# Attention that starts after two of eight projection groups, with projections as pairs of 64-column matmuls

**Profile.** The page is one execution under the profiler, slowest core; times in us unless marked ns, Lnnn a source line. Parts: engine busy times, 40 slices in busy tenths (PEclk is TensorE's granted clock), DMA queues, the critical chain, the costliest instruction groups (busy, mean ns, idle before and its releaser), DMA issues. The chain is left out here.

```text
span 2505.6 us, 39942 instructions; the slowest of 8 cores (2489.1 to 2505.6 us)
## 1 busy us (share of the span) xinstructions
PE 2124.2 (85%) x11648; PEld 750.5 (30%) x11648; DVE 1952.9 (78%) x2660; ACT 1521.5 (61%) x1904; POOL 221.8 (9%) x236
## 2 busy tenths in 40 slices
PE   3589999999998399989999999998652899999998
PEld 1232222222222134432222222222110444444444
DVE  4759999999999278759999977773545788888886
ACT  1249999999999144448888888888111333333333
POOL 1000000000000000000000000000212222222222
PEclk9799999999999799999999999999775999999999
DMA  9360222012100922122334323241887000000000
GB/s 177 105 126 1 42 42 42 21 22 42 34 1 1 122 80 77 67 85 83 104 110 110 108 78 78 67 107 54 186 190 170 1 35 35 35 35 26 26 35 26
DMA packets 158353, 174.47 MB, mean 70 GB/s; under 512 B 116256, under 2 KB 120352, under 8 KB 158000
## 3 DMA queue, kind: packets, MB, share of 16 engines
q1 hardware_dynamic: 118816, 148.84, 21.3%
q0 software_dynamic: 39328, 23.08, 6.9%
HBM read 124.58 MB, written 44.70 MB: 68 GB/s over the span
## 5 line engine op out<-in xcount | busy, mean ns | idle before, releaser
L548 DVE TENSOR_TENSOR a_msk<-a_psS,a_emask 128x1024 f32<-128x1024 f32 x512 | 593.6, 1216 | 26.5 <-PE a_psS L708 21.6
L635 ACT ACTIVATE a_ebf<-a_msk 128x1024 bf16<-128x1024 f32 x512 | 532.3, 1053 | 41.2 <-DVE a_msk L548 13.3
L640 ACT ACTIVATE a_ebf<-a_psS 128x1024 bf16<-128x1024 f32 x512 | 505.5, 1028 | 78.9 <-PE a_psS L708 75.8
L707 PE MATMUL a_psS<-a_qb,a_kb 64*128 64x512 bf16 x1024 | 394.1, 385 | 71.9 <-ACT a_ebf L640 41.8
L718 PE MATMUL a_pA<-a_ebf,c_v_all 128*64 128x512 bf16 x1024 | 413.4, 404 | 17.5 <-ACT a_ebf L635 17.0
L719 PE MATMUL a_pA<-a_ebf,c_v_all 128*64 128x512 bf16 x1024 | 414.7, 405 | 0.0
L708 PE MATMUL a_psS<-a_qb,a_kb 64*128 64x512 bf16 x1024 | 397.3, 388 | 0.0
L724 PE MATMUL a_pB<-a_ebf,c_ones 128*64 128x512 bf16 x1024 | 391.8, 383 | 0.0
L723 PE MATMUL a_pB<-a_ebf,c_ones 128*64 128x512 bf16 x1024 | 389.6, 380 | 0.8 <-ACT a_lsum L624 0.2
L679 PE MATMUL a_pj<-c_u_fm,c_wqk 128*128 128x512 bf16 x960 | 325.9, 387 | 11.2 <-DVE a_kb L532 4.2
L707 PEld LDWEIGHTS a_psS<-a_qb,a_kb 64*128 64x128 bf16 x1024 | 94.7, 93 | 491.8 <-issue 491.8
(11 more groups left out here) (155 smaller groups left out, 3021.8 us busy)
## 6 DMA issues: line engine op xcount, KB each, us to landing
xs<-r_xt SPq DMA_DIRECT2D x32, 512.0 KB, 3.4
a_emask<-a_gtab SPq DMA_DIRECT2D x16, 992.0 KB, 9.1
p_wch<-f_wg SPq DMA_DIRECT2D x22, 512.0 KB, 4.7
p_wch<-f_wu SPq DMA_DIRECT2D x22, 512.0 KB, 4.9
p_wch<-f_wd SPq DMA_DIRECT2D x32, 352.0 KB, 3.8
r_xt<-x SPq DMA_DIRECT2D x16, 512.0 KB, 4.1
r_xt<-xs SPq DMA_DIRECT2D x16, 512.0 KB, 4.0
f_xt<-xs SPq DMA_DIRECT2D x16, 512.0 KB, 3.3
```

The source lines that it names most:

```text
L548: v.tensor_tensor(m3, p3, e3, ALU.mult).then_inc(mk, 1)
L635: s.activation(out=ebf[g % NE][:], in_=msk[g % NM][:], func=AF.Exp).then_inc(ex, 1)
L640: s.activation(out=ebf[g % NE][:], in_=psS[g % 2][:], func=AF.Exp, scale=np.float32(0.125)).then_inc(ex, 1)
L707: pe.matmul(psS[g % 2][:, 0:512], k[0:64, ksl], q[0:64, qsl], start=True, stop=True, tile_position=(0, 0))
```

**Timings so far.**

| what | value |
|---|---|
| time, median of 3 runs | 2498.96 us (2497.66 to 2668.22) |
| profiled execution, its own time | 2507.13 us |
| its span, slowest core (core 4) | 2505.6 us; all cores 2489.1 to 2505.6 us |
| TensorE matmul busy | 2124.2 us (85%), x11648 |
| VectorE busy | 1952.9 us (78%) |
| ScalarE busy | 1521.5 us (61%) |
| GpSimd busy | 221.8 us (9%) |
| projection matmuls (L679, into `pj`) | x960, 387 ns mean of one |
| first score matmul of layer 0, of layer 1 | at 169.39 us, at 1103.09 us |

**Task.**

```python
# layer 0
x = x + attn0(layernorm(x))          # scores * decay mask, softmax, P @ V, @ Wo.T
x = x + ffn0(layernorm(x))           # FP6 block quantisation, one 1024 x 1024 matmul
# layer 1
x = x + attn1(layernorm(x))          # plain softmax attention, residual and layer norm inside
x = x + ffn1(layernorm(x))           # FP4 block quantisation of x and w; gate, up, down (2816)

def attention(x):                    # per layer
    q, k, v = proj(Wq, bq), proj(Wk, bk), proj(Wv, bv)
    s = einsum('bhqd,bhkd->bhqk', q, k) / 8          # layer 0: s = s * decay_mask[None]
    return einsum('bhqk,bhkd->bhqd', softmax(s), v)
```

**Modification.** The attention's serial start makes two groups instead of eight. Group 2 is made in steps 0 and 1 (four matmuls each), groups 3 to 6 in steps 2 to 17 (two a step), group 7 in steps 20 to 23 (two a step), and the groups from 8 on from step 24 on, by `PROJECT_AT` as before, so that they end at step 471 instead of 447. Each projection matmul of 128 columns is written as two of 64 columns on the two column halves of the array, with the same moving data. The copies of ScalarE and VectorE move accordingly. Semaphores of the layer norm's statistics and of the q and k weights are shared between stages.

```diff
     def pqk(i):
-        return pA[1] if i < 8 and i % 2 else pj
+        return pA[1] if i == 1 else pj
+
+    def projecting(g):
+        if g < 2:
+            return 2, range(4 * g, 4 * g + 4)
+        if g < 18:
+            c = 2 * ((g - 2) % 4)
+            return 3 + (g - 2) // 4, range(c, c + 2)
+        if 20 <= g < 24:
+            return 7, range(2 * g - 40, 2 * g - 38)
+        if 24 <= g < NSTEP - 40:
+            return 8 + (g - 24) // 8, PROJECT_AT[g % 8]
+        return None, ()
...
@@ vector_heads, layer 1
-            for i in range(8):
-                qk_copy(i)
+            qk_copy(0)
+            qk_copy(1)
             units = prep.vector_units(v)
             for h in range(64):
                 advance(units, 2)
+                if h < 3:
+                    qk_copy(2 + 2 * h)
                 if h % 2 == 0 and h >= 2:
                     weigh(h // 2 - 1)
-                advance(units, 8)
-                if h < 56:
-                    qk_copy(8 + h)
+                if h < 3:
+                    advance(units, 5)
+                    qk_copy(3 + 2 * h)
+                    advance(units, 3)
+                else:
+                    advance(units, 8)
+                    if h < 59:
+                        qk_copy(5 + h)
@@ scalar_heads, layer 0
-            for i in range(8):
+            for i in range(2):
                 qk_copy(i)
...
-                if g % 8 == 7 and g < NSTEP - 64:
-                    qk_copy(g // 8 + 8)
+                i, cs = projecting(g)
+                if NC - 1 in cs:
+                    qk_copy(i)
@@ tensor_heads, qk_project
-                if i >= 8:
+                if i >= 2:
                     pe.wait_ge(qe, i)
-                elif i >= 2:
-                    pe.wait_ge(qe, i - 1)
-            inst = pe.matmul(pqk(i)[:], wqk[hp % 2][:, j * D + c * 128:j * D + c * 128 + 128],
-                             u_fm[:, c * T + ts * 512:c * T + (ts + 1) * 512], start=(c == 0), stop=(c == NC - 1))
+            w0, u = j * D + c * 128, u_fm[:, c * T + ts * 512:c * T + (ts + 1) * 512]
+            pe.matmul(pqk(i)[0:64, :], wqk[hp % 2][:, w0:w0 + 64], u, start=(c == 0), stop=(c == NC - 1),
+                      tile_position=(0, 0))
+            inst = pe.matmul(pqk(i)[64:128, :], wqk[hp % 2][:, w0 + 64:w0 + 128], u, start=(c == 0), stop=(c == NC - 1),
+                             tile_position=(0, 64))
@@ tensor_heads
-        for i in range(8):
+        for i in range(2):
             for c in range(NC):
                 qk_project(i, c)
...
-                if g < NSTEP - 64:
-                    for c in PROJECT_AT[g % 8]:
-                        qk_project(8 + g // 8, c)
+                i, cs = projecting(g)
+                for c in cs:
+                    qk_project(i, c)
```

More of the change, by code:

```diff
@@ L76, in __init__, with layer_norm_stats @@
         self.eye_d = nc.inline_tensor(np.eye(128, dtype=BFNP), name="eye_bf")
-        self.qk_in = [[nc.alloc_semaphore(f"qk_weights_in{n}{i}") for i in range(2)] for n in range(2)]
+        self.qk_in = [nc.alloc_semaphore(f"qk_weights_in{i}") for i in range(2)]
+        self.bn = Tally(nc, "half_statistics")
         self.wo_in = [nc.alloc_semaphore(f"wo_in{i}") for i in range(2)]
         self.w_loaded = nc.alloc_semaphore("ffn_weights_in")
-def layer_norm_stats(v, x, lst, c, bn, nbn, mean_var):
+def layer_norm_stats(v, x, lst, c, bn, mean_var):
     for i in range(2):
-        v.bn_stats(lst[:, c + 6 * i:c + 6 * i + 6], x[:, i * 512:(i + 1) * 512]).then_inc(bn, 1)
-    v.wait_ge(bn, nbn)
+        v.bn_stats(lst[:, c + 6 * i:c + 6 * i + 6], x[:, i * 512:(i + 1) * 512]).then_inc(bn.sem, bn.up())
+    v.wait_ge(bn.sem, bn.n)
     v.bn_aggr(lst[:, c + 12:c + 14], lst[:, c:c + 12]).then_inc(mean_var, 1)
@@ L376, in pqk @@
     def pqk(i):
-        return pA[1] if i < 8 and i % 2 else pj
+        return pA[1] if i == 1 else pj
[10 more added lines that the diff above has]
+        return None, ()
     c_in = sem("consts_in")
-    w_in = cm.qk_in[layer]
+    w_in = cm.qk_in
     qk, qe = sem("qk_projected"), sem("qk_copied")
@@ L386, in heads @@
         x_in = [sem(f"x_in{i}") for i in range(4)]
-        bn, mv_s, ln_s, rstd_s, u_s = sem("bn"), sem("mean_var"), sem("ln_var"), sem("rstd"), sem("u_written")
+        mv_s, ln_s, rstd_s, u_s = sem("mean_var"), sem("ln_var"), sem("rstd"), sem("u_written")
         tr, cp = sem("transposed"), sem("u_fm_copied")
@@ L481, in stats @@
                 v.wait_ge(u_s, t - 1)
-            layer_norm_stats(v, xt[t % 4], lst, (t % 2) * 16, bn, 2 * t + 2, mv_s)
+            layer_norm_stats(v, xt[t % 4], lst, (t % 2) * 16, cm.bn, mv_s)
         def normalise(t):
@@ L673, in qk_project @@
                 if i % 8 == 0:
-                    pe.wait_ge(w_in[hp % 2], 32 * (hp // 2 + 1))
-                if i >= 8:
+                    pe.wait_ge(w_in[hp % 2], 32 * (layer * NHP // 2 + hp // 2 + 1))
+                if i >= 2:
                     pe.wait_ge(qe, i)
-                elif i >= 2:
-                    pe.wait_ge(qe, i - 1)
-            inst = pe.matmul(pqk(i)[:], wqk[hp % 2][:, j * D + c * 128:j * D + c * 128 + 128],
-                             u_fm[:, c * T + ts * 512:c * T + (ts + 1) * 512], start=(c == 0), stop=(c == NC - 1))
+            w0, u = j * D + c * 128, u_fm[:, c * T + ts * 512:c * T + (ts + 1) * 512]
[3 more added lines that the diff above has]
+                             tile_position=(0, 64))
             if c == NC - 1:
@@ L772, in rows0 @@
     x_in, st = [sem(f"x_in{i}") for i in range(4)], [sem(f"stored{i}") for i in range(4)]
-    om, oa, bna, mva, rsa, ua = sem("projected"), sem("added"), sem("bn"), sem("mean_var"), sem("rstd"), sem("u")
+    om, oa, mva, rsa, ua = sem("projected"), sem("added"), sem("mean_var"), sem("rstd"), sem("u")
     q, tq, cq = Tally(nc, "r0_quant"), sem("xq_transposed"), sem("xq_copied")
     xq = sem("quantised")
-    fm, fa, bnb, mvb, rsb, ubs = sem("ffn"), sem("ffn_added"), sem("bn1"), sem("mean_var1"), sem("rstd1"), sem("u1")
+    fm, fa, mvb, rsb, ubs = sem("ffn"), sem("ffn_added"), sem("mean_var1"), sem("rstd1"), sem("u1")
     tu, cu, vm, vc = sem("u1_transposed"), sem("u1_copied"), sem("v_projected"), sem("v_copied")
@@ L811, in gpsimd_r0 @@
                             in_=src.ap().rearrange("(c p) f -> p c f", p=128)
-                            [:, :, hp * 128:(hp + 1) * 128]).then_inc(cm.qk_in[1][hp], 16)
+                            [:, :, hp * 128:(hp + 1) * 128]).then_inc(cm.qk_in[hp], 16)
     def vector_r0(v):
@@ L843, in vector_r0 @@
                     v.wait_ge(ua, t - 1)
-                layer_norm_stats(v, xt[t % 4], lsta, (t % 2) * 16, bna, 2 * t + 2, mva)
+                layer_norm_stats(v, xt[t % 4], lsta, (t % 2) * 16, cm.bn, mva)
             if 3 <= t:
@@ L857, in vector_r0 @@
                 v.wait_ge(fa, k + 1)
-                layer_norm_stats(v, xt[k % 4], lstb, k * 16, bnb, 2 * k + 2, mvb)
+                layer_norm_stats(v, xt[k % 4], lstb, k * 16, cm.bn, mvb)
     def scalar_r0(s):
@@ L996, in rows1 @@
     x_in, st = [sem(f"x_in{i}") for i in range(3)], [sem(f"stored{i}") for i in range(3)]
-    om, us, ya, bn, mv, ln, rs, zs, xb, xo = (sem("projected"), sem("u"), sem("y"), sem("bn"), sem("mean_var"),
-                                              sem("ln_var"), sem("rstd"), sem("z"), sem("x_beta"), sem("x_next"))
+    om, us, ya, mv, ln, rs, zs, xb, xo = (sem("projected"), sem("u"), sem("y"), sem("mean_var"),
+                                          sem("ln_var"), sem("rstd"), sem("z"), sem("x_beta"), sem("x_next"))
     chunks = [(wgT, stgs[0], c, I_DIM) for c in range(NC)] + [(wuT, stgs[1], c, I_DIM) for c in range(NC)]
@@ L1053, in vector_r1 @@
                 v.wait_ge(xo, t - 1)
-            layer_norm_stats(v, yv[t % 2], lst2, c, bn, 2 * t + 2, mv)
+            layer_norm_stats(v, yv[t % 2], lst2, c, cm.bn, mv)
             if t:
```

**Outcome.** Faster: a run takes 1.5% less time than it did.

| | before | after |
|---|---|---|
| time of the undisturbed runs | 2497.66 to 2498.96 us | 2459.32 to 2461.79 us |
| ratio after / before | | 0.9848, 95% interval 0.9826 to 0.987 |
| profiled execution, its own time | 2507.13 us | 2459.32 us |
| its span, slowest core (core 4 in both) | 2505.6 us | 2457.7 us |
| median span of the eight cores | 2493.9 us | 2449.4 us |

The kernel is 1.5% faster, some 38 us. The profiled execution of the kernel before took 2507.13 us, some 9 us more than its other runs, so differences between the two profiles can come out a few us too large.

A forecast was written before the change was run, and what follows sets the result against it. The prediction took attention to fill most of the time, with TensorE, VectorE and ScalarE running close together. Its terms, 7 + 4 + 14 + 19 = 44 us of gain, gave 2455 us, range 2432 to 2483 us.

The forecast's parts named there:

- the first term: Serial start of each layer: six projection groups leave it, 10.3 us go; 7 us kept in layer 0, 4 us in layer 1.
- the second: Attention steps: projections as 64-column pairs save TensorE 0.44 us in eight steps; 14 us kept in layer 0, 19 in layer 1.
- The mechanism of the pairs: From projection to weighted sum on TensorE: 0.24 us with 64-column pairs instead of 0.32 us, in six of eight steps.
- The term in layer 1: Layer 1's attention: VectorE, 94% busy, lets through most of the pairs' saving of at most 25 us, so 19 us.
- the end of the projections: End of each layer's projection steps: the last 24 of the steps that carried projections carry none.
- The way to the other side: Projection pairs: halves streaming the same columns do not overlap, 0.2 us more per projection, about 2650 us; chance of slower 0.04.

**Why the prediction was right in the sum, and where two of its terms were wrong.**

The forecast was 2455 us, a gain of 44 us: 11 us from starting each layer's attention with two projection groups instead of eight, 33 us from writing the projections as 64-column pairs. The kernel went from 2498 to 2460 us, a gain of 38 us. That the sum held is partly luck: the first term was wrong in sign, and the second, too small by 10 us, covered for it.

**The main cause of the faster time is the pairs.** With the projections written as pairs of 64-column tiles and nothing else changed, the kernel took 2448.4 us against 2493.0 us, ratio 0.9827, some 43 us; with the earlier start (and the shared semaphores) and nothing else it took 2501.2 us, ratio 1.0041, some 10 us longer. The whole change has 0.9848.

**The mechanism of the pairs was as forecast.** The prediction read from the trace that TensorE starts the weighted sum's 64-column tiles 0.32 us after a 128-column projection, but a 64-column pair 0.24 us after another. After the change projection and weighted sum are 0.24 us apart, and a step with one projection takes 1.09 us on TensorE instead of 1.19 us. It was confirmed from the other side: with 128-column projections kept, but standing two by two in four of eight steps instead of spread over six, steps 24 to 448 of layer 1 (of its 512) got 12.4 us shorter, while the same regrouping of pairs changed nothing there.

**Its size in layer 0 was right, in layer 1 too small.** Forecast were 14 us in layer 0, since VectorE needs some 9.6 us of the 10 us of eight steps whatever TensorE does, and 19 us in layer 1. With the pairs alone steps 24 to 448 lost 14.4 and 26.0 us. The term in layer 1 was mis-sized because TensorE's saving was put at 0.44 us in eight steps, 25 us a layer at most: the row sum after the weighted sum also comes sooner (0.21 to 0.22 instead of 0.24 us), which six times in eight steps makes some 0.15 us more. By the start-to-start times of whole steps (1.195 and 1.41 us with one and two projections before, 1.09 and 1.31 us with pairs) the saving is 0.63 us in eight steps, an estimated 33 us in the 53 times eight. The share that comes through in layer 1 was about right: 19 of 25 us forecast, 26 of 33 us measured. It is smaller where VectorE quantises most (98% busy: 64 steps went from 81.7 to 78.1 us) than later (from 80.5 to 75.8 us).

**The earlier start was the step that failed.** The prediction moved 48 matmuls from each layer's serial start into steps 0 to 23 and kept 7 us of 10.3 in layer 0 and 4 us in layer 1. It counted engine time and put the wait for the one PSUM buffer at nothing in layer 0; it looked for late copies only on VectorE's side in layer 1. In layer 0 the loss was at ScalarE: each of the groups 3 to 6 begins one step after the one before it ended, in the same PSUM buffer, whose copy stands behind an exp in ScalarE's queue; group 7 begins three steps after, and there the log and the reciprocal of the row sums stand ahead of the copy too. TensorE waited five times for 1.5 to 2.0 us, 9.3 us in all, its granted clock was 0.91 in the first 40 us, and the first 24 steps took 42.4 us instead of 29.5. With two of the groups put into a second buffer, these steps took 33.0 us. So of the 12.9 us lost there, 9.4 us were the wait with the lower clock that goes with it. Measured against the kernel with the pairs alone, the start part of the change lost 6.3 us in layer 0, where 7 us were forecast as kept (8.5 us earlier, then 13.9 us and 0.9 us more in steps 0 to 24 and 448 to 472), and kept 1.6 us of the 4 us in layer 1 (8.6 us earlier, 4.4 and 2.6 us more).

**The prediction also had the end of the projections the wrong way round.** It said that the last 24 of the steps that carried projections carry none. In fact the projections now end 24 steps later: steps 448 to 471 carry some that had none. With the earlier start alone these steps took 1.8 us longer in layer 0 and 4.3 us in layer 1.

**What was left of the start is small too.** Moved matmuls are not removed ones: 24 more of them in 24 steps are an estimated 5.2 us of TensorE by the 1.72 us that eight take. Against the kernel with the pairs alone, the one with the earlier start and two buffers starts 9.4 us sooner in layer 0 and has 9.1 us less between the attentions, but its first 24 steps are 4.5 and 4.4 us longer and the steps 448 to 472, 1.0 and 2.6 us. What is left, 6.4 us at the last mark of the attention, can't be told in the time: ratios 0.9831 and 0.9827, but three of the four runs with two buffers took 2443.2 to 2446.8 us and all four with the pairs alone 2447.0 to 2454.3 us. Whether a few microseconds of it are real stays open.

**The way to the other side** that the prediction named, halves that do not overlap as they stream the same columns, did not happen: both halves of a pair start at 409.11 us in the profile and the weighted sum follows at 409.35 us. Eight pairs in a row take 1.72 us, as eight single matmuls did.

**What to carry to other kernels.**

Where matmuls of different tile shapes alternate, read the pitch from start to start across each pair of neighbours, count the passages between shapes, and write a full-width matmul as tiles of its neighbours' shape where that takes a passage out; the pair costs the same by itself and saved 0.10 us a step here. Moving matmuls out of a serial start into steps where the same engine is already full brings little, and before doing it follow the output buffer of each moved group to the engine that frees it: a copy that queues behind that engine's step work needs steps of distance, or a second buffer. Two steps without a projection left waits of at most 0.2 us where only an exp stood ahead of the copy, and 1.5 us where the log and the reciprocal did too. Spread moved work with an eye on what it is put in front of: with a second projection ahead of each block's last row sum VectorE's waits for the reciprocal were 6.8 us longer in sum. Test the parts of a compound change one at a time: here one part made all of the gain and the other, by itself, made the kernel 0.4% slower.

**What the runs showed of the hardware that was not expected.**

- Within a series of row sums and weighted sums the pitch depends on what stood before: the row sum follows the weighted sum by 0.24 us right after scores or a 128-column projection, and by 0.21 us when a 64-column pair preceded both. The cost of a passage between shapes is thus spread over two gaps: 0.32 and 0.24 us against 0.21 us each.
- Some pauses of TensorE of nearly 2 us were followed by stretches at the lower clock, and some were not. In the kernel after, on core 4, five pauses of 1.5 to 2.0 us end at 165.7, 172.6, 181.3, 190.2 and 199.1 us. After the first the granted clock stayed at 1.00 until 170 us, and after the fourth until 195 us. After the second and the third it was 0.50 from 173 to 175 us and from 183 to 185 us; the windows of 5 us around them show 0.74 and 0.77.

```profile
165.00:170.00 5.00, 4.26 (x34) 1.56 (x34) 3.15 (x4) 3.11 (x5) 0.00 (x0) 1.00 0.01 3
170.00:175.00 5.00, 3.03 (x18) 0.87 (x16) 1.93 (x2) 3.13 (x4) 0.00 (x0) 0.74 0.00 0
175.00:180.00 5.00, 4.37 (x32) 1.49 (x30) 4.12 (x4) 2.55 (x3) 0.00 (x0) 0.92 0.00 0
180.00:185.00 5.00, 3.66 (x20) 1.20 (x20) 2.00 (x2) 2.93 (x4) 0.00 (x0) 0.77 0.00 0
```
